# Low halves of four hidden chunks on GpSimd, and two reorderings, in an attention and feed forward kernel

## What was changed

The lo halves of chunks 0 to 3 of the first rows are computed by GpSimd, between the steps of the second rows' rstd. On VectorE the steps of the second rows' norm keep their order and have fewer instructions between them; around `rows_norm(1)` the order of `hidden` and `hidden_lo` is another, and `x2_split(1)` stands ahead of `hidden(7)`. In attention the hi half of the first moved head is made ahead of step 4's exponentials on ScalarE, and its lo half ahead of step 4's p_lo on VectorE.

```diff
--- before.py
+++ after.py
@@ -408,13 +408,23 @@
                 cols = slice(g * PT, (g + 1) * PT)
                 rsqrt(rstd, var_eps, mv[:, cols, 1], ln_eps, cols, post_mv, post_eps, post_rstd, 2 * g + i + 1)
 
+            def hidden_lo(u):
+                g, o = chunk(u)
+                pool.wait_ge(h_hi, u + 1)
+                to = slice(g * HQ, (g + 1) * HQ)
+                nc.gpsimd.tensor_tensor(h[1][:, o, to], h32[u % NF][:, :], h[0][:, o, to], ALU.subtract).then_inc(h_lo[u], 1)
+
             p_sum_split(WHOLE + 3)
             row_rstds(0, 0)
             row_rstds(0, 1)
             for e in range(WHOLE + 4, ITEMS):
                 p_sum_split(e)
-            for i in range(2):
-                row_rstds(1, i)
+            hidden_lo(0)
+            row_rstds(1, 0)
+            hidden_lo(1)
+            hidden_lo(2)
+            row_rstds(1, 1)
+            hidden_lo(3)
             for t in range(HT):
                 rsqrt(rstd, var_eps, mv[:, t:t + 1, 1], ln_eps, slice(t, t + 1), y_mv, y_eps, y_rstd, t + 1)
 
@@ -540,9 +550,9 @@
                         out_split(2 * k)
                     if s == AT_Q:
                         q_evac(k + 1, ps_aux)
-                    exps(n)
                     if s == AT_MOVED[0]:
                         qt_moved_evac(k + 1, 0)
+                    exps(n)
                     if s in AT_SCALE:
                         q_scale(k + 1, AT_SCALE.index(s))
                     if s == AT_MOVED[1]:
@@ -807,11 +817,12 @@
                         qt_moved_split(k + 1, 1)
                     if s == AT_Y_EVEN:
                         y_add(2 * k)
+                    if s == AT_QT[0]:
+                        qt_moved_split(k + 1, 0)
                     p_split(n)
                     if s in AT_TURN:
                         q_turn(k + 1, AT_TURN.index(s))
-                    if s == AT_QT[0]:
-                        qt_moved_split(k + 1, 0)
+                    if s == AT_DEN_EVEN:
                         den_inverse(2 * k)
                     if s == 0:
                         sum_unit(2 * k, 2)
@@ -971,26 +982,22 @@
             hidden(0)
             y_add(ITEMS - 1)
             hidden(1)
-            hidden_lo(0)
             dve.wait_ge(y_added, ITEMS)
             rows_moments(1, rows_stats(1, 0))
             centred = rows_centre(1)
             hidden(2)
-            hidden_lo(1)
             summed = rows_residual(1, centred)
             hidden(3)
-            hidden_lo(2)
             rows_moments(1, rows_stats(1, summed))
             hidden(4)
-            hidden_lo(3)
-            hidden(5)
             hidden_lo(4)
             rows_norm(1)
+            hidden(5)
+            hidden_lo(5)
             hidden(6)
-            hidden_lo(5)
-            hidden(7)
             hidden_lo(6)
             x2_split(1)
+            hidden(7)
             hidden_lo(7)
```

## The computation

```python
def attn(x):                                   # 16 heads of 128, one key and value head
    xn = layernorm(x, g_norm)
    q, (k, v) = xn @ Wq, split(xn @ Wkv)
    q, k = 4 * l2norm(16 * q), 4 * l2norm(k)
    return layernorm(softmax(q @ k.T) @ v @ Wout, g_out)

x = layernorm(x + attn(x))
gate = silu((x @ w_gate_int8) * s_gate)        # 256 -> 1024
up = (x @ w_up_int8) * s_up
x = layernorm(x + ((gate * up) @ w_down_int8) * s_down)
```

## Baseline

| | |
|---|---|
| time, median of 2 runs | 293.46 us (292.96 to 293.96) |
| the profiled execution's own time | 293.73 us |
| its span on the slowest core, core 5 | 291.9 us (all cores 289.9 to 291.9) |
| mean granted clock of TensorE, by core | 0.989 to 0.999 |
| busy over the span: PE, DVE, ACT, POOL | 94%, 93%, 69%, 17% |
| busy from 30 to 240 us: PE, DVE, ACT, POOL | 205.66, 203.75, 165.82, 26.06 us of 210.00 |
| busy from 262.0 to 271.3 us: PE, DVE, ACT, POOL | 8.59, 8.71, 5.10, 2.04 us of 9.30 |
| busy from 271.3 to 285.3 us: PE, DVE, ACT, POOL | 13.99, 11.24, 7.45, 1.79 us of 14.00 |
| chain that ended last, shares | DVE 52%, PE 20%, issue 16%, ACT 7%, DMA 2%, POOL 2% |
| a lo of 128x256 on DVE (L967) | 0.41 us |
| a lo of 128x512 on POOL (wq_lo, L379) | 1.27 us |

### Its profile

One profiled execution on the slowest core, in us unless ns is written; L12 is line 12 of the kernel. 1 busy time (PEld: TensorE's weight loads), 2 busy tenths in 40 slices (PEclk: granted clock), 3 DMA queues, 4 the chain that ended last, 5 costly groups with the idle time before them and its releaser, 6 DMA issues.

```text
span 291.9 us, 4538 instructions; the slowest of 8 cores (289.9 to 291.9 us)
## 1 busy us (share of the span) xinstructions
PE 274.7 (94%) x1600; PEld 237.4 (81%) x1600; DVE 270.9 (93%) x448; ACT 202.5 (69%) x299; POOL 48.2 (17%) x97
## 2 busy tenths in 40 slices
PE   6799999999999999999999999999999999899991
PEld 4687877888788878887888788878899999799891
DVE  3988999989998999899999999999899999999794
ACT  1386998588788878887888777876748653525560
POOL 2373120120012001200120012001203110402022
PEclk9799999999999999999999999999999999999997
DMA  4870121021102110211021101110000000000011
GB/s 141 195 149 23 55 54 38 0 72 38 36 0 72 39 36 0 76 36 36 2 72 36 39 1 36 36 38 1 0 2 0 0 3 2 0 0 2 0 39 36
DMA packets 16935, 10.53 MB, mean 36 GB/s; under 512 B 4624, under 2 KB 16400, under 8 KB 16912
## 3 DMA queue, kind: packets, MB, share of 16 engines
q1 hardware_dynamic: 16640, 10.24, 13.4%
q10 hardware_dynamic: 272, 0.00, 0.0%
HBM read 6.56 MB, written 0.52 MB: 24 GB/s over the span
## 4 chain that ended last, share of the span: by engine, by line
DVE 52%; PE 20%; issue 16%; ACT 7%; DMA 2%; POOL 2%; DVEq 0%; POOLq 0%; SPq 0%
DVE p_lo L686 12%; DVE sum_a L697 10%; DVE acc_y L738 7%; PE ps_aux L1073 6%; PE ps_s L1217 3%; ACT p L502 2%; DVE sum_a L692 2%; ACT p_hi L503 2%; PE ps_out L1123 2%; DVE q_turns L664 2%; PE ps_s L1099 2%; DMA x_own<-in_L_attn_x_dram 2%; DVE oT_lo L731 2%; DVE sum_b L886 2%; DVE wq_lo L712 2%
## 5 line engine op out<-in xcount | busy, mean ns | idle before, releaser
L502 ACT ACTIVATE p<-ps_s 128x1024 f32<-128x1024 f32 x60 | 61.7, 1028 | 33.9 <-PE ps_s L1099 33.9
L686 DVE TENSOR_TENSOR p_lo<-p,p_hi 128x1024 fp32r<-128x1024 f32 x60 | 72.6, 1211 | 4.6 <-ACT p_hi L503 4.6
L503 ACT ACTIVATE p_hi<-ps_s 128x1024 fp32r<-128x1024 f32 x60 | 61.4, 1024 | 0.0
L1099 PE MATMUL ps_s<-qT_lo,kT_hi 128*128 128x512 f32 (+1 forms) x152 | 55.3, 364 | 3.3 <-DVE qT_lo L668 3.1
L1099 PE MATMUL ps_s<-qT_hi,kT_lo 128*128 128x512 f32 (+1 forms) x152 | 54.4, 358 | 0.0
L1099 PE MATMUL ps_s<-qT_hi,kT_hi 128*128 128x512 f32 (+1 forms) x152 | 54.3, 357 | 0.0
L1123 PE MATMUL ps_out<-p_hi,v_lo 128*128 128x512 f32 (+1 forms) x136 | 51.5, 379 | 0.0
L1123 PE MATMUL ps_out<-p_lo,v_hi 128*128 128x512 f32 (+1 forms) x136 | 50.2, 369 | 0.0
L1123 PE MATMUL ps_out<-p_hi,v_hi 128*128 128x512 f32 (+1 forms) x136 | 49.9, 367 | 0.0
L1099 PEld LDWEIGHTS ps_s<-qT_lo,kT_hi 128*128 128x128 f32 x152 | 28.6, 188 | 10.6 <-DVE qT_lo L668 5.8
L386 POOL CAST p_sum_hl<-p_sum 128x32 fp32r<-128x32 f32 x19 | 9.0, 474 | 143.3 <-DVE p_sum L703 143.3
(11 more groups left out here) (175 smaller groups left out, 571.3 us busy)
## 6 DMA issues: line engine op xcount, KB each, us to landing
qT<-q_turns SPq DMA_DIRECT2D x48, 64.0 KB, 2.1
wq_raw<-in_L_attn_Wq_dram SPq DMA_DIRECT2D x8, 256.0 KB, 3.9
wo_raw<-in_L_attn_Wout_dram SPq DMA_DIRECT2D x8, 256.0 KB, 2.8
x_own<-in_L_attn_x_dram SPq DMA_DIRECT2D x2, 256.0 KB, 4.6
x_other<-in_L_attn_x_dram SPq DMA_DIRECT2D x2, 256.0 KB, 3.3
out_dram<-y SPq DMA_DIRECT2D x4, 128.0 KB, 1.7
wkv_raw<-in_L_attn_Wkv_dram SPq DMA_DIRECT2D x1, 256.0 KB, 6.0
wi_gate<-in_L_ffn_w_gate_dram SPq DMA_DIRECT2D x1, 256.0 KB, 6.2
```

The source lines that it names most:

```text
L502: act.activation(p32[n % NB][:, :], ps_s[n % 2][:, :], ACT.Exp, scale=SCALE)
L503: act.activation(p_hi[n % NB][:, :], ps_s[n % 2][:, :], ACT.Exp, scale=SCALE).then_inc(p_done, 1)
L686: nc.vector.tensor_tensor(p_lo[n % NB][:, :], p32[n % NB][:, :], p_hi[n % NB][:, :], ALU.subtract).then_inc(p_lo_done, 1)
L1099: ins = pe.matmul(ps_s[n % 2][:, j * (W // per):(j + 1) * (W // per)], kT[a][:, (j0 + j) * P:(j0 + j + 1) * P], qT[k % 2][w][:, hd, q], st ...
```

## On the chip

Change in run time: +0.49%.

The changed kernel took 294.73 us in the median against 293.26 us for the kernel before, timed beside it. The ratio is 1.0049, with a 95% interval of 1.0027 to 1.0071, so it is slower by 0.8 to 2.1 us. The profiled execution has a span of 293.8 us.

The account below looks back on a forecast made before the run. The prediction took both touched places, attention and the end, to be bound by chains the change shortens little. Its terms were 0 us in attention and -0.7 + 0.7 + 0.1, about 0, at the end: 293.2 us, range 291.3 to 294.3.

Parts of the forecast that it names:

- Attention: 0 us in spite of 3.1 us of stall: In attention, TensorE's stall for the first moved q's lo half (3.1 us over six periods) goes, but the period stays: 0 us.
- Four low halves leave VectorE and bring x2 0.7 us sooner: At the end, four lo halves of 0.41 us leave VectorE, about 1.3 us; x2 of the second rows is ready 0.7 us sooner.
- The low half of chunk 3 up to 0.3 us late for its down product: On GpSimd, low halves estimated at 0.65 us each, in time for their down products or 0.3 us late.
- TensorE's own wait for x2: At the second rows, x2 coming 0.7 us sooner takes most of TensorE's 0.73 us wait.
- The pairs cost 0.7 us up to x2T_lo and 0.1 us behind it: At the end, lo 5 and 6 each wait about 0.45 us for ScalarE; x2T_lo 0 to 0.6 us later; terms +0.7, +0.1.

## Looking back

### Why the prediction was wrong

The forecast was no change, 293.2 us in a range of 291.3 to 294.3 us. Measured were 294.73 us against 293.26 us, slower by a ratio of 1.0049 (1.0027 to 1.0071).

The main cause is the new order of the last hidden chunks on VectorE, in which a product `hidden(u)` is followed at once by its own low half. ScalarE makes the high half in between (0.42 us), so VectorE stands for 0.48 us before each low half, three times ahead of the low half of the second rows' transposed copy (x2T_lo) and once behind it, where the old order filled that time with the next product. With this order alone put into the kernel before, the last normalisation came 1.52 us later and the time rose to a ratio of 1.004 (1.0004 to 1.0075). With this order alone taken out of the changed kernel, the last normalisation came 1.56 us sooner, and the time was 293.02 us, a ratio of 1.0 to before (0.9962 to 1.0037). The intervals of these times overlap; the last normalisation, which the 8 cores of a run place within 0.06 us, decides.

- **Attention: 0 us in spite of 3.1 us of stall. Right.** The stall for the first moved q's low half went, and TensorE's waits for the y addition grew from 0.9 to 5.2 us. The period kept its 29.40 us, and with only these two reorderings the ratio was 0.999 (0.9962 to 1.0018), so the stall was not on the path. What is on it was read from the trace and not tested: in the kernel before, VectorE was busy for 203.75 of the 210.00 us from 30 to 240 us and waited for p_hi for 4.6 us more, and that wait did not change.
- **Four low halves leave VectorE and bring x2 0.7 us sooner. Wrong.** This step failed. x2 of the second rows started 0.30 us sooner and was done 0.11 us later. The forecast priced the subtractions on GpSimd for those who wait for them, and gave them no price on VectorE. But two residual operations took 1.71 us instead of 0.87 and two x2 operations 1.14 us instead of 0.73, together 1.25 us, while GpSimd subtracted beside them. Four subtractions that nobody needed, added to the kernel before, made VectorE's operations 1.85 us longer and the last normalisation 1.86 us later. With memsets in place of the subtractions, and the old order, both pairs had their old durations and the last normalisation came 1.25 us sooner than with subtractions in that order. That is where the gain went: against the kernel before, moving the four is worth 1.14 us with memsets and costs 0.11 us with subtractions. The forecast's 1.3 us for four low halves is not 4 x 0.41 = 1.64 us but fits the 0.33 us from the start of each to the next instruction; for its 0.7 us at x2 it gave no working. A memset is shorter too (0.31 us), so it stays open whether it was GpSimd's reading or the time it took that held VectorE up.
- **The slowdown of VectorE beside GpSimd.** The Trainium skill's page "SBUF — State Buffer", section "Who interferes with whom", says that VectorE and GpSimd share one pair of SBUF ports, that an operation of VectorE with two SBUF inputs contends with a GpSimd operation that reads SBUF and not with one that only writes it, and that `tensor_scalar` can hold the pair in a 2-port mode. The traces agree on the first and the last point: operations with two SBUF tensors took up to 0.96 us and the `tensor_scalar` of x2 up to 0.82 us beside subtractions that had begun before them. On the memset they are weak evidence: the residual pair kept 0.87 us with one inside it, but VectorE had begun first.
- **The low half of chunk 3 up to 0.3 us late for its down product. Mis-sized, and without weight.** TensorE waited 1.00 us for it, since the subtraction took 0.84 us and stood behind an rstd. The wait is there unchanged when the old order is put back into the changed kernel, and there TensorE's transposes of x2, which come next, begin 0.16 us after x2 is done, against 0.14 us in the kernel before. So it costs next to nothing. TensorE's own wait for x2, 0.73 us before, went, as forecast.
- **The pairs cost 0.7 us up to x2T_lo and 0.1 us behind it. Right in kind, half the size.** The forecast had x2T_lo start 0 to 0.6 us later; it started 1.33 us later. The waits were 0.48 us each, as said (0.45), but from a product to its low half it took 0.95 and 0.96 us where the old order took 0.40 us from a product to the next instruction. So from the end of x2 to x2T_lo it took 2.66 us instead of 1.44 us (changed kernel 19.90 - 16.10 - 1.14; before 18.57 - 16.40 - 0.73), 1.22 us more. A third such wait, before the low half of chunk 4, was not in the forecast; it stood where the old order has `hidden(5)`, so moving that product behind x2 did not bring x2 forward. Behind x2T_lo, where `hidden(7)` and its low half now stand, another 0.34 us were lost. And all this was set against a gain of 0.7 us in x2 that did not come.

The sum by the runs is +0.11 us for the work on GpSimd, +1.56 us for the pairs, 0 for attention, +1.67 us in the trace; the timed difference, 294.73 - 293.26 = 1.47 us, fits it. The forecast's terms for the first two were -0.7 and +0.8 us, so each missed by about 0.8 us, and both in the same direction. (Its terms add up to +0.1 us; the 293.2 us that it named lies 0.3 us under the 293.46 us before.)

### What to carry to other kernels

Before work goes to GpSimd, look at what VectorE does beside it. An operation that came to a subtraction of 0.73 to 0.84 us already under way took 0.41 to 0.55 us longer, so work of 0.41 us moved off VectorE can come back in each neighbour that meets it. Look in the trace for neighbours that keep their time (here `bn_stats`, and a low half that VectorE began first), or leave the work where it is.

Where one engine makes A, another turns it to B and the first then needs B, keep one independent operation between A and the use of B. Here the order that did so was worth 1.5 us; with the operations between taken out, each gap became a wait.

A stall of TensorE that repeats each period is no gain to be had until the chain that closes the period is followed all the way round. Here 3.1 us of it moved from one semaphore to another.

### What the runs showed of the hardware that was not expected

- A VectorE operation of 0.37 to 0.48 us can double beside a GpSimd subtraction of 128x256 (0.73 to 0.84 us): a lo half took 0.96 us, one residual operation 0.95 us, one x2 operation 0.82 us (the longest of each line in the traces). GpSimd began first each time. Where VectorE began first, by 0.16 us, a low half of two SBUF tensors kept its 0.42 us, and GpSimd's subtraction took 0.84 us, where the one beside `bn_stats` took 0.75 us.
- Not everything is held up. The two `bn_stats`, one SBUF tensor each, took 0.74 us beside a subtraction and without one:

```profile
263.79 0.75 POOL L415 TENSOR_TENSOR h_lo<-h,h_hi 128x256 fp32r<-128x256 f32 x1 [3.34 <-ACT h_hi L593]
263.84 0.74 DVE L859 BATCH_NORM_STATS2 stats<-acc_y 128x6 f32<-128x256 f32 x2
```

- The held-up part is counted as busy time in the profile, not as a wait. VectorE was busy 271.2 us in the changed kernel and 270.9 us before, with four operations of 0.41 us fewer, and only the mean duration of a line, or its longest one, shows it.
- The 8 cores of a run agreed within 0.06 us in each of the marks (start of x2, x2T_lo, last normalisation), while the interval of a timed ratio was 0.4 to 0.8% wide, 1.3 to 2.2 us. A difference of 0.1 us is to be had from marks in the trace, not from the times.
